# Second whole maximum over other groups of tiles, and three steps between the maxima moved to other engines

## The diff under test

Pool multiplies tiles 2, 4, 6 and 8 in place of 2, 5 and 8. ScalarE shifts x only of batches 0 and 1; VectorE does it for batches 2 and 3. The partial maxima are taken over tiles 0-3, 4-7, 8-10 and 11 in place of one per batch. The six scales of the gate and up rows are made by one instruction in place of four.

```diff
-H_POOL = [2, 5, 8]
+H_POOL = [2, 4, 6, 8]
...
-        us = tbuf[0:IT[2], 0:2 * S].rearrange("p (n c) -> p n c", n=2)
+        us = tbuf[:, 0:2 * S].rearrange("p (n c) -> p n c", n=2)
...
-                if n in (0, 3):
-                    x_shifted(2 + n // 3)
...
             def x_rounded(b):
-                dve.wait_ge(q["xr_ready"], b + 1)
                 v = xqt[:, b, :]
-                link(nc.vector.tensor_scalar(v, xn[:, NT * b:NT * b + NT, :].rearrange("p t d -> p (t d)"), -MAGIC, QMAX, ALU.add, ALU.min))
+                full = xn[:, NT * b:NT * b + NT, :].rearrange("p t d -> p (t d)")
+                if b < 2:
+                    dve.wait_ge(q["xr_ready"], b + 1)
+                else:
+                    dve.wait_ge(q["nt_copied"], b + 1)
+                    link(nc.vector.tensor_scalar(full, full, rqs[:, 0:1], MAGIC, ALU.mult, ALU.add))
+                link(nc.vector.tensor_scalar(v, full, -MAGIC, QMAX, ALU.add, ALU.min))
                 nc.vector.tensor_scalar(v, v, -QMAX - 1.0, None, ALU.max).then_inc(q["xq_ready"], 1)
...
+            def hidden_max(lo, hi, slot):
+                dve.wait_ge(q["h_ready"], sum(n < hi for n in H_DVE))
+                dve.wait_ge(q["hp_ready"], sum(n < hi for n in H_POOL))
+                dve.wait_ge(q["h_cleared"], 1)
+                tiles = h0.rearrange("p b n c -> p (b n) c")[:, lo:hi, :]
+                link(nc.vector.tensor_reduce(axb[:, 1, slot:slot + 1], tiles, AX.XY, ALU.max, apply_absolute_value=True))
+
+            nc.vector.tensor_scalar(gus[:, :], wmx[:, 0:6], qs[:, 0:1], None, ALU.mult).then_inc(q["gus_ready"], 1)
             x_rounded(0)
             x_rounded(1)
...
+            hidden_row(0)
+            hidden_row(1)
+            x_rounded(2)
+            hidden_row(3)
+            x_rounded(3)
+            hidden_row(5)
+            hidden_max(0, 4, 0)
+            hidden_row(7)
+            hidden_max(4, 8, 1)
+            hidden_row(9)
+            hidden_row(10)
+            hidden_max(8, 11, 2)
+            hidden_row(11)
+            hidden_max(11, 12, 3)
             whole_max(1)
```

More of the change, by code:

```diff
@@ L850, in x_rounded @@
             def x_rounded(b):
-                dve.wait_ge(q["xr_ready"], b + 1)
                 v = xqt[:, b, :]
-                link(nc.vector.tensor_scalar(v, xn[:, NT * b:NT * b + NT, :].rearrange("p t d -> p (t d)"), -MAGIC, QMAX, ALU.add, ALU.min))
-                nc.vector.tensor_scalar(v, v, -QMAX - 1.0, None, ALU.max).then_inc(q["xq_ready"], 1)
-            for j in range(2):
-                nc.vector.tensor_scalar(gus[:, 3 * j:3 * j + 2], wmx[:, 3 * j:3 * j + 2], qs[:, 0:1], None, ALU.mult)
-                ins = nc.vector.tensor_scalar(gus[0:IT[2], 3 * j + 2:3 * j + 3], wmx[0:IT[2], 3 * j + 2:3 * j + 3], qs[0:IT[2], 0:1], None, ALU.mult)
@@ L859, in _ @@
-            ins.then_inc(q["gus_ready"], 1)
+                full = xn[:, NT * b:NT * b + NT, :].rearrange("p t d -> p (t d)")
[5 more added lines that the diff above has]
+                link(nc.vector.tensor_scalar(v, full, -MAGIC, QMAX, ALU.add, ALU.min))
+                nc.vector.tensor_scalar(v, v, -QMAX - 1.0, None, ALU.max).then_inc(q["xq_ready"], 1)
@@ new lines, in hidden_row @@
+            def hidden_row(n):
+                b, i3 = divmod(n, 3)
+                w = IT[i3]
+                dve.wait_ge(q["silu_ready"], n + 1)
+                dve.wait_ge(q["u_put"], n + 1)
+                nc.vector.scalar_tensor_tensor(h0[0:w, b, i3, :], up_bank[n % 4][0:w, :], gus[0:w, 3 + i3:4 + i3],
+                                               sg[0:w, n % 4, :], ALU.mult, ALU.mult).then_inc(q["h_ready"], 1)
+            def hidden_max(lo, hi, slot):
[4 more added lines that the diff above has]
+                link(nc.vector.tensor_reduce(axb[:, 1, slot:slot + 1], tiles, AX.XY, ALU.max, apply_absolute_value=True))
```

## The program it belongs to

```python
def _act_fake_quant(x, clip_factor):
    scale = sigmoid(clip_factor) * max(abs(x)) / 127.0
    return clip(round(x / scale), -128.0, 127.0) * scale

xq   = _act_fake_quant(x, clip_x[0])                 # first whole maximum
gate = einsum('bsh,ih->bsi', xq, quant(w_gate))      # 352 hidden features
up   = einsum('bsh,ih->bsi', xq, quant(w_up))
h    = _act_fake_quant(silu(gate) * up, clip_down[0])  # second whole maximum
out  = einsum('bsi,hi->bsh', h, quant(w_down))
```

## Baseline

| what | value |
|---|---|
| median of 3 runs | 294.57 us |
| profiled execution | 294.16 us, its span 292.4 us |
| TensorE busy | 265.2 us (91%) |
| VectorE busy | 204.6 us (70%) |
| ScalarE busy | 203.9 us (70%) |
| Pool busy | 101.9 us (35%) |
| mean granted TensorE clock | 0.985 |
| chain that ended last | PE 52%, DVE 6%, ACT 2% of the span |

### Profiler output for the unedited kernel

How to read it: one execution, slowest core, us unless ns; L and a number is a source line. 1 busy time by engine, 2 the same in 40 slices (tenths; PEclk the granted TensorE clock), 3 DMA queues, 4 the chain that set the end, 5 groups by cost and what they waited for, 6 DMA issues and landing times.

```text
span 292.4 us, 5817 instructions
## 1 busy us (share of the span) xinstructions
PE 265.2 (91%) x2103; PEld 191.4 (65%) x2107; DVE 204.6 (70%) x535; ACT 203.9 (70%) x303; POOL 101.9 (35%) x119
## 2 busy tenths in 40 slices
PE   8998989999989537779899999999999999999993
PEld 7875454765677326656555687776778578788872
DVE  3997776935896887799836787591548357745764
ACT  5736765298439738222677958898999987957991
POOL 3892995079940400210211000550202702107180
PEclk9999999999999897999999999999999999999998
DMA  7636000000000000000000000000010000010001
GB/s 229 173 109 185 3 2 1 2 2 2 0 1 2 0 0 0 2 0 3 2 1 2 0 2 0 2 0 3 0 38 1 0 2 0 0 39 0 0 1 72
DMA packets 4573, 6.47 MB, mean 22 GB/s; under 512 B 1181, under 2 KB 2898, under 8 KB 4546
## 3 DMA queue, kind: packets, MB, share of 16 engines
q1 hardware_dynamic: 3426, 3.47, 4.0%
q0 software_dynamic: 848, 2.35, 2.7%
q10 hardware_dynamic: 272, 0.28, 0.3%
HBM read 5.06 MB, written 1.05 MB: 21 GB/s over the span
## 4 chain that ended last, share of the span: by engine, by line
PE 52%; DVE 6%; ACT 2%; issue 1%; POOL 1%; DVEq 0%; POOLq 0%
PE ps L1110 6%; PE ps L1099 6%; PE ps L1112 5%; PE ps L1100 5%; PE ps L1101 5%; PE ps L1111 5%; PE ps L1009 3%; PE ps L991 2%; PE ps L950 2%; PE ps L971 1%; PE ps L1017 1%; PE ps L1045 1%; PE ps L1088 1%; PE ps L1034 1%; DVE mxr L700 1%
## 5 line engine op out<-in xcount | busy, mean ns | idle before, releaser
L782 DVE TENSOR_TENSOR hhl<-hf,hhl 128x512 fp32r<-128x512 f32 x64 | 42.8, 689 | 27.1 <-ACT hf L574 24.5
L504 ACT ACTIVATE p<-ps 117x1024 f32<-117x1024 f32 (+1 forms) x48 | 46.2, 1021 | 15.2 <-PE ps L1001 15.2
L700 DVE TENSOR_REDUCE mxr<-ps 128x8 f32<-128x616 f32 x64 | 47.6, 793 | 12.6 <-PE ps L981 12.3
L573 ACT ACTIVATE hhl<-ps,b 128x512 fp32r<-128x512 f32 x64 | 46.1, 720 | 10.8 <-PE ps L1112 6.1
L574 ACT ACTIVATE hf<-ps,b 128x512 f32<-128x512 f32 x64 | 46.2, 722 | 0.0
L891 PE MATMUL ps<-ones 128*128 128x128 f32 x230 | 35.9, 303 | 1.8 <-POOL ones L390 1.0
L891 PEld LDWEIGHTS ps<-ones 128*128 128x128 f32 x230 | 32.5, 213 | 7.0 <-issue 3.5
L347 POOL TENSOR_SCALAR veps<-mv 128x4 f32<-128x4 f32 x16 | 5.2, 328 | 80.7 <-DVE mv L630 80.4
L447 POOL TENSOR_TENSOR lq<-ebase,lg 128x32 f32<-128x32 f32 x4 | 22.4, 5588 | 19.0 <-DVE lg L821 18.9
L1110 PE MATMUL ps<-hhl,w2l 128*128 128x512 f32 x64 | 26.8, 418 | 0.0
L1099 PE MATMUL ps<-x1buf,w1l 128*128 128x512 f32 x64 | 26.4, 412 | 0.0
(11 more groups left out here) (188 smaller groups left out, 569.8 us busy)
## 6 DMA issues: line engine op xcount, KB each, us to landing
x<-in_x SPq DMA_DIRECT2D x4, 256.0 KB, 4.6
w1raw<-in_w POOLq DMA_DIRECT2D x1, 1024.0 KB, 6.3
w2raw<-in_w POOLq DMA_DIRECT2D x1, 1024.0 KB, 6.8
out<-xn SPq DMA_DIRECT2D x4, 256.0 KB, 2.0
ctxw<-in_ctxw SPq DMA_DIRECT2D x1, 280.0 KB, 4.8
kmo<-in_kmo POOLq DMA_DIRECT2D x1, 220.0 KB, 7.2
ctxw<-in_ctxw ACTq DMA_DIRECT2D x1, 192.5 KB, 4.0
wqo<-in_wqo SPq DMA_DIRECT2D x1, 192.0 KB, 4.9
```

The source lines that it names most:

```text
L504: act.activation(p[0:w, j, 2 * half:2 * half + 2, :], pair_of("key", u, j, half)[0:w], ACT.Exp, scale=SCALE).then_inc(q["p_ready"], 1)
L573: act.activation(hh[:, b % HR, :], bank_of("w1", 1, b), ACT.Gelu, bias=b1[:, b % NH:b % NH + 1])
L700: nc.vector.tensor_reduce(mxr[:, u % 2, j, 2 * half:2 * half + 2, :], heads[:, :, :, 0:M], AX.X, ALU.max).then_inc(q["tok_maxed"], 1)
L782: nc.vector.tensor_tensor(hl[:, b % HR, :], hf[:, b % HF, :], hh[:, b % HR, :].bitcast(F32), ALU.subtract).then_inc(q["h_lo"], 1)
```

## Measured

New time over old: 1.0051, so slower.

The changed kernel took 296.87 us, the median of 13 runs (295.66 to 299.04), against 294.65 us for the kernel before (median of 13 runs, 293.94 to 296.31). The ratio is 1.0051, with a 95% interval of 1.0030 to 1.0073: about 1.5 us slower on 294.65 us, where 1.3 us faster was forecast. The two medians lie 2.2 us apart, more than the ratio says; the times of the kernel before fall into two groups, seven of 13 from 293.94 to 294.65 us and five from 295.92 to 296.31 us, so that their median moves easily. 296.87 us lies outside the forecast range of 292.4 to 294.7 us.

A forecast was written before the change was run, and what follows sets the result against it. VectorE was taken to bound the stretch between the first and second whole maximum. Waiting of 1.8 us, less 0.15 us added work and 0.3 us new gaps, gave about 1.3 us gain: 293.4 us, range 292.4 to 294.7 us.

The forecast's parts named there:

- VectorE sets the end of the stage between the two maxima: From the hidden tensor's first row (92.0 us) to the last batch maximum (108.6 us), VectorE works or waits and bounds the end.
- about 0.3 us was allowed: New VectorE gaps at dependent steps between the two maxima, taken off the gain as about 0.3 us.
- About 1.8 us of VectorE's waiting would nearly all go: Between the maxima: 1.2 us for Pool's product, 0.53 us for ScalarE and small gaps; nearly all should go.
- The maxima cost the same, about 7.0 us: VectorE's regrouped partial maxima read as many columns as before, so they take about 7.0 us in all.
- VectorE's work grows by about 0.15 us, with 0.42 us for each added scaling: One VectorE row of about 0.71 us goes and two 128x512 scalings of 0.42 us come: about 0.15 us more work.
- The gain of 1.3 us: Whole kernel: waiting removed, less added VectorE work and new gaps, 1.8 - 0.15 - 0.3 = about 1.3 us faster.
- The risk named, that TensorE idles longer and then runs at the lower clock: Before the second maximum, TensorE idleness grows from 4.73 to some 6 us; the lower clock eats the gain: 295.8 us.

## Afterwards

### Why the prediction was wrong

**The main cause.** The change made the kernel slower because VectorE's scaling and rounding steps of x (one-input instructions that read and write SBUF, the on-chip buffer that the engines share) stood still while Pool multiplied a tile. Three of these steps took 1.54, 0.84 and 1.33 us instead of 0.43 to 0.47, 0.47 to 0.48 and 0.29 us, and all six took 4.92 us. With Pool's products cut to 8 of 512 columns and VectorE's work unchanged, the six took 2.43 us, the stage between the two maxima fell from 20.8 to 18.3 us, and the kernel took 293.78 us, where the changed kernel run beside it took 296.48 us.

The Trainium skill, "SBUF — State Buffer", section "Who interferes with whom", says that VectorE in a mode that uses two ports and Pool exclude each other for a whole instruction, whichever starts first, and that reductions on this chip are never concerned. The traces agree: the steps ended 0.15 to 0.3 us after the product that they met, and a maximum over 2048 columns took 2.27 us beside a running product of Pool, the same as with the products cut short. That the steps ran in such a mode is not shown by itself.

Point by point:

- **VectorE sets the end of the stage between the two maxima: right.** In the kernel after it was busy for 13.76 of the 14.00 us from 96 to 110 us (gaps of 0.24 us, where about 0.3 us was allowed), and what it lost there arrived at the end: the rest of the span after the first residual sum of the feed-forward is 175.3 to 175.7 us in all six traces, those of the kernel before and of the experiments included.
- **About 1.8 us of VectorE's waiting would nearly all go: right.** The wait of 1.2 us for Pool ahead of the first maximum and that of 0.53 us ahead of the second product are gone from the profile.
- **The maxima cost the same, about 7.0 us: right.** 2.27 + 2.29 + 1.75 + 0.69 = 7.00 us.
- **VectorE's work grows by about 0.15 us, with 0.42 us for each added scaling: this step failed.** The price of one scaling alone was nearly right (0.47 us). What was missing is that the price of such a step depends on what Pool does when it starts. At the prices forecast the six steps on x would take 2.3 us, and they took 4.92 us. The change itself brought about the meeting: ScalarE, freed of its shifts, hands Pool its tiles 2, 4 and 6 at the very time when VectorE now does six steps on x. In the kernel before, VectorE made four such steps there, on x that ScalarE had shifted beforehand; none of them met a product of Pool, and they took 0.42 and 0.29 us. Whether the two added steps or the new times of Pool's products did more to bring the meetings about was not separated.
- **The gain of 1.3 us: the rest of the sum holds for the stage.** With Pool's products cut short, and so without the meetings, the stage was 19.78 - 18.33 = 1.45 us shorter than before the change, and the kernel was 1.1 us faster (0.5 to 1.8 us). Add 2.46 us for the meetings, and the stage is 1.0 us longer, as measured. (Taken from the 294.57 us on record, a gain of 1.3 us gives 293.3 us; the 293.4 us that was written is 0.1 us off its own sum, which changes nothing here.)
- **The risk named, that TensorE idles longer and then runs at the lower clock: real, but the smaller part, and the sum put nothing for it.** TensorE idled 7.24 us (5.95 us in a second trace) instead of 4.73 us, and the way from the last maximum to the rounding of the hidden tensor took 2.23 instead of 1.93 us; 0.4 us more was lost on the way to the first residual sum, in one of two traces. It is not the main cause: with Pool's products cut short TensorE idled 7.25 us and lost the same 0.3 and 0.4 us, and that kernel was still faster than the one before. Filling the idle time with matmuls brought back the first 0.3 us, the 0.4 us later stood in its trace all the same, and the kernel stayed at 296.55 us. The 295.8 us named for this risk lie nearer to the measured time than the forecast does, but by luck: 1.0 us of the loss has another cause.

The sum of what was measured: 1.0 us in the stage, 0.3 us at the maximum and 0 to 0.4 us at the down projection make 1.3 to 1.7 us, and the ratio of 1.0051 on 294.65 us is 1.5 us (0.9 to 2.2 us); in a second series of runs the medians of the two kernels, 295.03 and 296.48 us, lay 1.45 us apart. Without the move of the shifts no gain and no cost of the change could be measured: with ScalarE shifting x of batches 2 and 3 again, and Pool's four tiles and the new groups of the maximum kept, no step stood still, the stage was 0.4 us shorter than before, the maximum's matmul at the lower clock took 0.3 us of that back, and the kernel took 294.81 us, not distinguishable from the kernel before.

### What to carry to other kernels

A time per instruction read from rows holds for the company in which the row stood: before moving a one-input SBUF step to VectorE, lay it against Pool's timeline, and price each overlap at what is left of Pool's instruction. Taking waits away on one engine shifts when the others start, so the overlaps of the kernel after have to be read from the new order and not from the old trace. If such a step must stay on VectorE, it should start while Pool is idle (the steps that did took 0.41 to 0.48 us and 0.29 to 0.30 us), or Pool's work should fall beside VectorE's maxima and its products that read PSUM (the buffer of matmul results), which were not slowed. No run here tried an order made for that.

### What the runs showed of the hardware that was not expected

- The profile books this standstill as busy time of VectorE, with no idle time and no releaser: the step of 1.54 us has no wait in its row, and the busy time of VectorE over the whole kernel rose from 204.6 to 207.5 us, by 2.9 us, of which the three stretched steps are 2.5 us. It shows only in the duration of one instruction beside the others of its shape.
- It is not a sharing of speed: the step that started 0.01 us after a product of 1.26 us took 1.54 us, about 1.1 us more than alone; the step of 0.84 us, which met the last 0.55 us of a product, lost 0.37 us; and the step of 1.33 us, which met the last 1.18 us, lost 1.04 us. Each lost nearly the whole overlap, 0.14 to 0.18 us less than it. Pool's own product took 1.35 us instead of 1.26 us where a VectorE step had started 0.08 us ahead of it and had 0.22 us left.
- It works the other way round too, and the trace of the kernel before already held it, behind the stage:

```profile
118.94 0.23 POOL L347 TENSOR_SCALAR veps<-mv 128x4 f32<-128x4 f32 x1 [17.11 <-DVE mv L630]
...
123.28 0.93 DVE L799 TENSOR_SCALAR tbuf<-hbuf 128x1536 bf16<-128x1536 f32 x1
...
123.52 0.77 POOL L347 TENSOR_SCALAR veps<-mv 128x4 f32<-128x4 f32 x1 [3.23 <-DVE mv L630]
```

The same small Pool instruction took 0.23 us with VectorE idle, which is also the median of its 16 times, and 0.77 us where a rounding step of VectorE was running and had 0.69 us left: 0.54 us more, again about 0.15 us less than the overlap. A search of the old trace for instructions longer than others of their shape could have shown the collision ahead of the change.
- Products on VectorE that read one input from PSUM took 0.75 us beside a running product of Pool, as they did alone. The Trainium skill, "VectorE: DVE Perf Modes", section "Mode 2×_2P — use both read ports for one tensor", gives a reason that fits: that mode needs its operands in SBUF, as PSUM has one read port. The 0.75 us agree with it; no run here moved a rounding step's source to PSUM.
- With 24 filling matmuls added, TensorE was busy for 5.5 us of its wait; the granted clock was 1.00 from 104 to 110 us and the next matmul ran at the higher level, but it was 0.82 from 110 to 114 us and 0.50 from 114 to 118 us. The same kernel without the filling had 0.50 in both of the last two stretches in one trace, and 0.56 and then 1.00 in another, so what sets the clock behind the next matmul stays open.
